# Own tables for the merge of each step, an earlier scan list, and down products one chunk later, in a fused MoE and Mamba kernel

**Profiler page.** One profiled execution on the slowest core, in us unless ns is written; L12 is line 12 of the kernel. 1 busy time (PEld: TensorE's weight loads), 2 busy tenths in 40 slices (PEclk: granted clock), 3 DMA queues, 4 the chain that ended last, 5 costly groups with the idle time before them and its releaser, 6 DMA issues. The chain is left out here.

```text
span 1781.4 us, 22496 instructions
## 1 busy us (share of the span) xinstructions
PE 1551.8 (87%) x7088; PEld 1165.3 (65%) x7088; DVE 1265.5 (71%) x2067; ACT 843.5 (47%) x1692; POOL 988.8 (56%) x1048
## 2 busy tenths in 40 slices
PE   5998887887899889888998799879987998889979
PEld 4665554546566567666776677667765776667868
DVE  4553587876868788968797879778977787777321
ACT  4443454543555346535553466346634564444323
POOL 1663354654767457636665566447644666458525
PEclk9999999999999999999999999999998999889989
DMA  4565221123323232423232333233322333233434
GB/s 161 205 217 192 75 95 50 63 77 103 133 90 113 97 121 92 138 88 116 95 126 96 98 115 128 89 104 116 126 95 73 124 114 113 80 112 131 133 100 149
DMA packets 73430, 202.35 MB, mean 114 GB/s; under 512 B 10049, under 2 KB 22561, under 8 KB 72929
## 3 DMA queue, kind: packets, MB, share of 16 engines
q1 hardware_dynamic: 65120, 175.75, 29.6%
q0 software_dynamic: 8192, 25.17, 4.6%
HBM read 175.46 MB, written 25.43 MB: 113 GB/s over the span
## 5 line engine op out<-in xcount | busy, mean ns | idle before, releaser
L1478 POOL TENSOR_TENSOR ring<-ring 128x512 f32<-128x512 f32 x192 | 256.9, 1338 | 378.9 <-DVE ring L1358 378.6
L808 PE MATMUL gub<-x_hi,wr 128*128 128x384 f32 (+2 forms) x1040 | 428.9, 412 | 29.1 <-DVE hid L1175 22.4
L889 PE MATMUL acc<-hid,w_down 128*128 128x384 f32 (+2 forms) x1040 | 408.1, 516 | 15.6 <-POOL hid L1457 15.5
L1457 POOL TENSOR_TENSOR hid<-hid,u_sb 128x384 f32<-128x384 f32 (+2 forms) x260 | 292.0, 1123 | 182.2 <-ACT u_sb L1041 168.0
L810 PE MATMUL gub<-x_hi,wr 128*128 128x384 f32 (+2 forms) x1040 | 370.0, 356 | 0.0
L809 PE MATMUL gub<-x_lo,wr 128*128 128x384 f32 (+2 forms) x1040 | 369.8, 356 | 0.0
L1352 DVE TENSOR_TENSOR_SCAN ring<-decays,side 128x512 f32<-128x512 f32 x256 | 310.4, 1213 | 40.1 <-ACT decays L1139 37.3
L1051 ACT ACTIVATE hid<-gub 128x384 f32<-128x384 f32 (+2 forms) x324 | 156.6, 483 | 365.9 <-PE gub L850 189.5
L1041 ACT ACTIVATE u_sb<-gub 128x384 f32<-128x384 f32 (+2 forms) x260 | 132.2, 508 | 336.6 <-PE gub L810 336.5
L1465 POOL TENSOR_TENSOR hid<-hid,weight 128x384 f32<-128x384 f32 (+2 forms) x240 | 267.6, 1116 | 29.6 <-ACT weight L1031 15.0
L889 PEld LDWEIGHTS acc<-hid,w_down 128*128 128x128 f32 x1040 | 185.7, 192 | 110.9 <-issue 41.8
(11 more groups left out here) (117 smaller groups left out, 1856.8 us busy)
## 6 DMA issues: line engine op xcount, KB each, us to landing
wr<-w_halves SPq DMA_DIRECT2D x234, 512.0 KB, 3.3
wm_gu<-in_w_mlp POOLq DMA_DIRECT2D x64, 256.0 KB, 3.1
w_halves<-wr SPq DMA_DIRECT2D x26, 512.0 KB, 3.2
wm_down<-in_w_mlp POOLq DMA_DIRECT2D x64, 128.0 KB, 2.7
w_raw<-in_w_gu SPq DMA_DIRECT2D x26, 256.0 KB, 3.7
rows<-parts SPq DMA_DIRECT2D x16, 384.0 KB, 2.3
cst<-rows SPq DMA_DIRECT2D x48, 128.0 KB, 2.5
xin<-in_x SPq DMA_DIRECT2D x8, 256.0 KB, 3.0
```

What stands on the lines that cost most here:

```text
L808: mm(out, w[:, 0, half, k, :], x_hi[:, k, a:b], start=(k == 0), stop=False)
L889: last = mm(acc[k][:, a:b], w, h[:, a:b], start=(c == 0), stop=(c == (MLP_CHUNKS if mlp else FFN_CHUNKS) - 1))
L1457: nc.gpsimd.tensor_tensor(h, h, u_sb[c % USLOTS][:, a:b], ALU.mult).then_inc(sem["hidden"], 1)
L1478: add(ysum, ysum, ring[:, ring_at(it)], ALU.add).then_inc(sem["y_sum"], 1)
```

**Starting point.**

| what | before |
|---|---|
| time, median of 3 runs | 1780.58 us (1778.83 to 1783.36) |
| the profiled execution's own time | 1783.27 us |
| its span | 1781.4 us |
| granted TensorE clock, mean | 0.958 |
| busy: TensorE matmul | 1551.8 us (87%) |
| busy: VectorE | 1265.5 us (71%) |
| busy: GpSimd | 988.8 us (56%) |
| busy: ScalarE | 843.5 us (47%) |

**Computes.**

```python
x = x + 0.5 * ffn(layernorm(x))      # MoE: 32 experts of width 96, top 6, and a shared one of width 192
x = x + attn(layernorm(x))
x = x + 0.5 * ffn(layernorm(x))      # the same weights again

# ffn
scores  = sigmoid(x @ gate_w)                          # (tokens, 32)
topk_w, topk_i = top_k(scores, 6)
topk_w  = topk_w / (sum(topk_w) + 1e-20)
combine = sum(one_hot(topk_i, 32) * topk_w[..., None], axis=1)
act     = silu(einsum('td,edf->tef', x, wg)) * einsum('td,edf->tef', x, wu)
out     = einsum('tef,efd,te->td', act, wd, combine) + silu(x @ sg) * (x @ su) @ sd

# attn: a Mamba mixer, then an MLP of width 1024
h = rmsnorm(x, ln1_w)
z, x_, B, C, dt = split(h @ in_proj_w.T)
dt = softplus(dt @ dt_proj_w.T + dt_proj_b);  x_ = silu(conv4(x_) + conv_b)
state = exp(dt * A) * state + dt * x_ * B              # scan over 256 tokens, 512 channels x 16 states
y = (sum(state * C) + x_ * D) * silu(z)
h = x + y @ out_proj_w.T
out = h + (silu(rmsnorm(h, ln2_w) @ gate_w.T) * (rmsnorm(h, ln2_w) @ up_w.T)) @ down_w.T
```

**Modification.** Each step gets tables of lengths of its own for both merges (steps 4, 5 and 6 take those of step 3). In steps 3 to 7 the light list starts after the first MLP chunk and not after the third. Down products come four chunks behind the gate products and not three, and `hid` has a fifth buffer. `lead` is a function that gives the same 6 for every step.

```diff
-WSLOTS, MSLOTS, HSLOTS, USLOTS = 6, 3, 4, 3
+WSLOTS, MSLOTS, HSLOTS, USLOTS = 6, 3, 5, 3
...
+def lead(t):
+    return LEAD
...
-    follow = norm("lnA") + norm("rms1") + merge(front(0, "next"), ln2, SPACE) if next_front else ln2
+    follow = norm("lnA") + norm("rms1") + merge(front(0, "next"), ln2, SPACES.get(t, SPACE)) if next_front else ln2
     light = norm("lnO") + norm("rmsO") + front(0, "own") if t == 1 else []
-    begun = merge(unit_items(t - 1, 0 if t == 1 else LEAD, UNITS // 2), front(1, "own") + ln1, SPACE)
+    space = SPACES.get(t, SPACE)
+    begun = merge(unit_items(t - 1, 0 if t == 1 else lead(t), UNITS // 2), front(1, "own") + ln1, space)
     light += begun
     units = unit_items(t - 1, UNITS // 2, UNITS)
-    light += merge(units, follow, SPACE) if follow else units
+    light += merge(units, follow, space) if follow else units
     last = [("yz", JC - 1), ("outp",), ("om",)] + norm("rms2")
-    light += merge(unit_items(t, 0, LEAD), last, SPACE) if next_front else last
-    weight = WEIGHT if next_front else ENDING
+    light += merge(unit_items(t, 0, lead(t + 1)), last, space) if next_front else last
+    weight = WEIGHTS.get(t, WEIGHT if next_front else ENDING)
...
         heavy = mlp_items() + ahead + ff
-        out = hand + heavy[:6] + keep + fetches + merge(heavy[6:-TAIL], light, weight) + heavy[-TAIL:]
+        out = hand + heavy[:2] + keep + fetches + merge(heavy[2:-TAIL], light, weight) + heavy[-TAIL:]
...
+WEIGHTS = {
+    0: {**WEIGHT, },
+    1: {**WEIGHT, "xm": 1.35, "unit": 3.62, "rt1": 1.28, "u": 0.82, ("n2", "rmsO"): 1.75,
+        ("split", 0, "own"): 2.16, ("sp", 0, "own"): 2.74},
+    2: {**WEIGHT, "zm": 0.39, "ub": 4.28, "cmb": 0.25},
+    3: {**WEIGHT, "nm": 0.65, "split": 0.37, "sr": 1.08, "xm": 0.46, "zm": 0.42, "dt": 0.42, "sp": 0.81,
+        "y0": 0.5, "ub": 1.43, "rt1": 0.28, "outp": 0.17, "u": 1.22, "down": 3.23, "cmb": 0.49,
+        ("n1", "rmsO"): 7.55, ("nc", "rmsO"): 2.81, ("n2", "rmsO"): 2.95, ("nm", "rmsO"): 0.92,
+        ("split", 0, "own"): 2.14, ("sr", 0, "own"): 0.84, ("dt", 0, "own"): 1.59,
+        ("xt", 0, "own"): 2.5, ("sr", 1, "own"): 1.17, ("z", 0, "own"): 12.23},
+    7: {**WEIGHT, "nc": 0.39, "sl": 1.2, "z": 0.62, "sp_x": 1.1, "down": 1.68, "cmb": 0.38,
+        ("split", 0, "own"): 1.87, ("sp", 0, "own"): 2.05},
+    8: {**ENDING, "y0": 0.91, "yz": 0.31, ("n1", "lnO"): 0.95, ("n2", "lnO"): 2.79, ("nc", "rmsO"): 0.91,
+        ("sr", 0, "own"): 1.09, ("unit", UNITS - 1, 7): 19.23},
+}
+SPACES = {
+    1: {**SPACE, "nm": 4.97, ("n1", "rms1"): 7.37, "sr": 3.91, "sl": 3.15, "xd": 6.16, "sp_dt": 2.34,
+        "y0": 1.71, "ub": 2.34, "unit": 2.56, "outp": 4.47, "om": 1.4, ("yz", JC - 1): 2.32,
+        ("n1", "rms2"): 2.2},
+    2: {**SPACE, ("n1", "rms1"): 2.05, ("nm", "rms1"): 5.67, "xc": 2.41, "xt": 7.7, "z": 1.11, "zm": 1.69,
+        "sp_dt": 2.25, "ub": 1.32, "om": 0.49, ("yz", JC - 1): 4.87},
+    3: {**SPACE, "n1": 1.06, "nc": 6.18, "n2": 3.83, ("n1", "rms1"): 7.17, "sl": 1.9, "xt": 1.01, "xm": 1.31,
+        "ub": 3.07, "unit": 1.96, "rt1": 1.38, "outp": 1.97},
+    7: {**SPACE, "nc": 12.16, ("n1", "rms1"): 5.3, "z": 1.61, "dt": 1.85, "ub": 1.46},
+    8: {**SPACE, "y0": 1.98, "ub": 1.76, ("n1", "rms2"): 3.78},
+}
+for t in (4, 5, 6):
+    WEIGHTS[t], SPACES[t] = WEIGHTS[3], SPACES[3]
 TAIL = 6
-DLAG = 3
+DLAG = 4
```

**Predicted.** It took TensorE, and its fixed order's interlock with VectorE, as the bound. Nearly all of 15.5 us plus some 10 to 12 made about 25 us; a few came back, net about 20: 1760 us, range 1738 to 1782.

**Effect.** The changed kernel takes 1711.37 us, median of 4 runs (1710.02 to 1715.44), against 1779.7 us of the kernel before on the same chip.

The account below looks back on a forecast made before the run.

Parts of the forecast that it names:

- the gain of the order: Scan items spread wider and starts moved by tables: a tenth to a fifth of TensorE's waits, some 10 to 12 us.
- short chains: Norm, router, transpose and output products on TensorE waiting for VectorE and ScalarE: roughly 60 us, a tenth to a fifth removable.
- Only the idle time can be taken away: On TensorE, only about 230 us of idle time could go, no arithmetic, as every product, scan and copy stays.
- The lag and the fifth buffer: Down products one chunk later: GpSimd gets about one chunk more, removing nearly all of TensorE's 15.5 us wait.
- The early start of the light list: Scan items starting two MLP chunks earlier spread VectorE's load; counted with the tables within some 10 to 12 us.
- The feared clock loss: A denser TensorE may be granted less clock; with reappearing waits, this returns a few of about 25 us.
- moved waits: Waits that end at VectorE partly reappear elsewhere; with less clock, this returns a few of about 25 us.
- the strongest counter-case: Early scan list delays gated products on VectorE; gate product's 22.4 us buffer wait grows by half, about 1790 us; slower: 0.10.

**Why the prediction was wrong.**

The direction was right and the size was not: 1760 us were forecast, with a range of 1738 to 1782, and the kernel takes 1711.37 us (ratio 0.9613, 0.9587 to 0.9639).

**The main cause.** The order of the items carries most of the gain. With the tables alone the kernel took 1730.8 us, 51 of the 68 us; with everything but the tables 1751.1 us. Within the tables it is the kind that orders the scan units among the other light items: alone it gave 1747.3 us, the kind that sets the light list against the chunks 1778.7 us, both together 1730.8 us. The four waits of TensorE for the scan (B fill, in-projection, router, C fill) came to 69.6 us before, 43.8 with the tables alone and 30.8 after the whole change. VectorE is busy for 71% of the span, but in the order before, short runs of mixer items stood in its list ahead of a scan that TensorE needed, and in other places it had little to do. Windows of 5 us with VectorE busy under 3 us fell from 66 to 48 with the tables alone and to 39 after, and TensorE's idle time between the ends of step 0 and step 8 from 194.3 to 165.0 and 140.4 us. One such wait, 2.56 us for a scan that stood behind three other VectorE operations, stayed (3.23 us) when only the shares against the chunks were changed, and shrank to 0.26 us with the new order within the light list as well. That the evener load is the cause of all of the gain, and not in part its sign, is argued from these traces and not isolated.

**The step that failed: the gain of the order was put at 10 to 12 us.** The forecast took a tenth to a fifth of some 126 us of waits (66 for the scan, 60 for short chains), with no row behind that fraction; and a tenth to a fifth of 126 us is 13 to 25 us, not 10 to 12. The order alone measured 51 us. The waits for the scan went from 46.2 + 13.4 + 6.2 + 3.8 = 69.6 to 16.8 + 8.7 + 1.7 + 3.6 = 30.8 us after the whole change: over half, and not a tenth to a fifth. With the tables alone they lost 25.8 us, over a third. Six waits of TensorE for short chains (for the norms, the routing, the convolution, the residual and the output) only went from 72.9 to 59.6 us, so for them the fraction held.

**"Only the idle time can be taken away" failed too.** Of the 71.0 us by which the span fell, 55.5 were idle time of TensorE and 15.5 its busy time (1551.8 to 1536.3 us) with the same 7088 matmuls. With the tables alone busy time was 1531.5 us, 20.3 less. Over half of this is, by an estimate, the clock. Between the ends of steps 0 and 8 TensorE's busy time at half clock was 115.7 us before, 93.8 after and 81.7 with the tables alone. Two gate matmuls start 0.32 us apart at half clock and 0.18 us apart at the full one, so, as an estimate, 21.9 us less at half clock save 9.6 us of the 17.2 by which busy time fell in these steps, and 34.0 us less save 14.9 of 20.4 with the tables alone. Waits of 2 us or more fell from 41 to 30 with the tables alone and to 26 after, and the trace shows matmuls behind some such waits at half the clock; that the fewer waits are what kept the clock up is argued, not isolated. Over the whole span this gain does not show in the change's clock (0.958 before, 0.955 after), since outside of these steps TensorE worked 24.7 us at half clock and not 11.6, and those parts were not longer for it.

**The lag and the fifth buffer were sized well as a first term.** About 15 us were forecast for the down products' wait on GpSimd. Alone, this part took the kernel from 1783.0 to 1766.2 us, and the direct wait fell from 15.5 to 3.8 us. On top of the tables it was worth 23 us (1730.8 to 1707.3). The difference between 17 and 23 us is within the intervals of these runs.

**The early start of the light list was counted as a gain, and in the final kernel none is seen.** With it taken out of the whole change the kernel took 1707.3 us, ratio 0.9585 (0.9553 to 0.9617), which overlaps that of the whole change. It was worth about 14 us where the old tables stood (1766.2 without it, 1751.1 with it, both with the lag). One reading, not isolated, is that it and the tables do the same thing, move VectorE's work out of crowded places, and are paid once.

**The feared clock loss did not come.** The forecast took about 5 us off for less clock on a denser TensorE and for moved waits. In steps 1 to 8 TensorE was busy for 87.2% of the time before and 90.3% after, and the granted clock was 0.956 before and 0.960 after. No run shows that a denser TensorE was granted less. The moved waits were real: the gate product's wait for its PSUM buffer rose from 22.4 to 29.1 us, a third and not the half of the strongest counter-case, but it was a small sum against the 38.8 us saved at the scan.

**What to carry to other kernels.**

When all engines walk one fixed list, size a reordering by all the waits that end on the crowded engine, and not by a small fraction of them; even at 71% busy, VectorE cost TensorE about 70 us of waits for the scan, of which new tables alone took over a third and the whole change over half. Add what the waits cost in clock: here a good part of the gain was work no longer done at half clock. Look at what stands ahead of the awaited instruction on its engine, and at the buffer that the waiting one asks for: if one of the two items could stand earlier, the wait is one of order and may be had. Test such parts singly and in pairs, since here tables and early list replaced each other, while the tables' two kinds gave more together (51 us) than one by one (33 and 4).

**What the runs showed of the hardware.**

A long wait can be paid twice. In the kernel before, TensorE stood for 2.56 us, up to 1005.76, and the granted clock, the third figure from the end of each row, then fell to 0.74 and 0.61:

```profile
1002.50:1005.70 3.20, 0.70 (x5) 0.27 (x3) 3.17 (x5) 3.19 (x6) 0.00 (x0) 1.00 0.00 0
1005.70:1008.40 2.70, 2.64 (x10) 2.07 (x10) 2.49 (x7) 0.03 (x2) 1.83 (x3) 0.74 0.01 3
1008.40:1011.00 2.60, 2.60 (x11) 2.28 (x11) 0.49 (x1) 1.42 (x4) 2.51 (x9) 0.61 0.53 159
```

In the kernel after, a wait of 2.04 us, up to 1045.97, left the clock at 1.00, and one of 2.84 us, up to 1056.70, was followed by over 5 us at 0.50, that is at 1.2 GHz of 2.4:

```profile
1045.97 1.99 PE L990 MATMUL side<-rn,w_in 128*128 128x256 f32 x8 [2.04 <-DVE ring L1386]
1056.70 0.66 PE L842 MATMUL gub<-x_hi,wr 128*128 128x384 f32 x1 [2.84 <-DVE hid L1209]
```

```profile
1046.00:1048.70 2.70, 2.70 (x14) 2.49 (x14) 1.90 (x3) 0.87 (x3) 1.91 (x2) 1.00 0.00 0
1048.70:1053.90 5.20, 5.17 (x31) 4.05 (x29) 4.19 (x6) 2.58 (x7) 3.73 (x4) 1.00 0.31 101
1053.90:1056.70 2.80, 0.00 (x0) 0.03 (x1) 2.73 (x5) 0.70 (x2) 1.57 (x2) 0.82 0.60 187
1056.70:1059.00 2.30, 2.30 (x8) 1.94 (x9) 2.30 (x3) 0.00 (x0) 2.22 (x2) 0.50 0.04 7
1059.00:1062.00 3.00, 3.00 (x7) 1.77 (x6) 1.73 (x6) 0.49 (x1) 1.38 (x2) 0.50 0.34 131
```

Behind the wait of 2.84 us the matmuls of 384 columns start 0.32 us apart:

```profile
1057.16 0.53 PE L843 MATMUL gub<-x_lo,wr 128*128 128x384 f32 x1
1057.48 0.53 PE L844 MATMUL gub<-x_hi,wr 128*128 128x384 f32 x1
```

At the full clock (1.00 from 690 to 694 us) the same matmuls start 0.18 us apart (kernel before, step 3):

```profile
692.27 0.34 PE L809 MATMUL gub<-x_lo,wr 128*128 128x384 f32 x1
692.45 0.35 PE L810 MATMUL gub<-x_hi,wr 128*128 128x384 f32 x1
```

So a gate product of 6 matmuls costs 6 x 0.14 = 0.8 us more in such a place. By the Trainium skill (TensorE: Matmul & The Clock Gate, section "Wait — 56ns, not 53.3ns?") back-to-back matmuls start the number of columns over 1.2 GHz apart while the array is cold, and over 2.4 GHz plus about 2.5 ns when warm. For 384 columns that is, as an estimate from that page, 0.320 us cold and 0.1625 us warm. The rows agree with the first (0.32 us) and show 0.18 us for the second; here the measured number decides.
